# q and k of every head on 64 partitions, the mask as eight rows of the score matmul, residual loads ahead of v's turn

**Profiler page.** How to read it: one execution, slowest core, us unless ns; L and a number is a source line. 1 busy time by engine, 2 the same in 40 slices (tenths; PEclk the granted TensorE clock), 3 DMA queues, 4 the chain that set the end, 5 groups by cost and what they waited for, 6 DMA issues and landing times.

```text
span 1849.5 us, 25241 instructions; the slowest of 8 cores (1810.4 to 1849.5 us)
## 1 busy us (share of the span) xinstructions
PE 1547.6 (84%) x8674; PEld 752.9 (41%) x8832; DVE 774.8 (42%) x1283; ACT 579.2 (31%) x1107; POOL 215.8 (12%) x351
## 2 busy tenths in 40 slices
PE   0687777777767767629999999999999999999998
PEld 0243334333434333314444444444444444444443
DVE  4566566656665646431241332321422313223212
ACT  1465455455545544321111111211121212112110
POOL 1000303030303030330010000100100100001000
PEclk9898889888988879759999999999999999999999
DMA  9575667665756654963020120120110301201101
GB/s 201 99 126 60 172 101 186 89 171 96 176 93 161 75 151 91 312 245 119 13 91 34 35 102 1 58 80 1 69 69 23 113 1 47 91 1 57 57 1 57
DMA packets 114731, 172.26 MB, mean 93 GB/s; under 512 B 71056, under 2 KB 72208, under 8 KB 112912
## 3 DMA queue, kind: packets, MB, share of 16 engines
q1 hardware_dynamic: 105328, 129.21, 25.6%
q0 software_dynamic: 9280, 41.42, 11.7%
HBM read 144.93 MB, written 60.82 MB: 111 GB/s over the span
## 4 chain that ended last, share of the span: by engine, by line
PE 66%; SPq 9%; DVE 7%; DMA 6%; issue 5%; ACT 3%; POOL 2%; another core or an unknown queue 0%; DVEq 0%; ACTq 0%; POOLq 0%
PE ps L616 18%; PE ps L624 18%; PE ps L602 18%; SPq L222 7%; PE ps L435 4%; DMA arena<-x 4%; PE ps L414 2%; DMA v_d<-arena 2%; POOL arena L341 1%; DVE arena L830 1%; SPq L252 1%; ACT arena L679 1%; PE ps L476 1%; PE ps L426 1%; DVE stat L789 1%
## 5 line engine op out<-in xcount | busy, mean ns | idle before, releaser
L616 PE MATMUL ps<-arena 128*128 128x512 bf16 x1504 | 361.4, 380 | 2.9 <-DVE arena L948 1.1
L624 PE MATMUL ps<-arena 128*128 128x512 bf16 x1504 | 360.2, 379 | 1.7
L975 DVE SCALAR_TENSOR_TENSOR arena<-ps,arena 128x512 bf16<-128x512 f32 x192 | 132.6, 691 | 499.0 <-PE ps L624 499.0
L602 PE MATMUL ps<-arena 128*128 128x512 bf16 x1504 | 332.3, 379 | 1.7
L772 ACT ACTIVATE arena<-ps 128x512 bf16<-128x512 f32 x192 | 114.5, 596 | 506.9 <-PE ps L616 506.9
L321 POOL TENSOR_TENSOR stat<-stat,mhalf 128x1 f32<-128x1 f32 x128 | 70.9, 554 | 1407.2 <-DVE stat L795 1406.5
L616 PEld LDWEIGHTS ps<-arena 128*128 128x128 bf16 x1536 | 150.5, 98 | 183.3 <-issue 3.0
L624 PEld LDWEIGHTS ps<-arena 128*128 128x128 bf16 x1536 | 150.4, 98 | 181.8 <-issue 1.0
L602 PEld LDWEIGHTS ps<-arena 128*128 128x128 bf16 x1536 | 149.4, 98 | 176.3
L515 PE MATMUL ps<-arena 128*128 128x512 bf16 x496 | 144.4, 423 | 42.6 <-DVE arena L852 41.8
L679 ACT ACTIVATE arena<-ps,ngmax 128x128 bf16<-128x128 f32 x512 | 141.0, 394 | 60.9 <-DVE ngmax L835 60.6
(11 more groups left out here) (63 smaller groups left out, 1408.2 us busy)
## 6 DMA issues: line engine op xcount, KB each, us to landing
arena<-x SPq DMA_DIRECT2D x64, 512.0 KB, 6.8
arena<-x_d SPq DMA_DIRECT2D x64, 512.0 KB, 4.9
x_d<-arena POOLq DMA_DIRECT2D x32, 512.0 KB, 4.0
y<-arena SPq DMA_DIRECT2D x32, 512.0 KB, 2.6
arena<-arena SPq DMA_DIRECT2D x16, 512.0 KB, 20.0
v_d<-arena SPq DMA_DIRECT2D x8, 1024.0 KB, 4.4
arena<-v_d SPq DMA_DIRECT2D x128, 64.0 KB
arena<-wg_b SPq DMA_DIRECT2D x3, 2048.0 KB, 20.4
```

Source lines behind the costliest of these rows:

```text
L602: mm = e.matmul(ps[:, b, :], hb[:, k, s * 128:(s + 1) * 128], wd[:, k, half * 512:(half + 1) * 512], start=(k == 0), stop=(k == 23))
L616: mm = e.matmul(ps[:, m % 2, :], wg[:, k, m * 128:(m + 1) * 128], xT2[:, k, :], start=(k == 0), stop=(k == 7))
L624: mm = e.matmul(ps[:, 2 + m % 2, :], wu[:, k, m * 128:(m + 1) * 128], xT2[:, k, :], start=(k == 0), stop=(k == 7))
L975: e.scalar_tensor_tensor(hb[:, m, :], ps[:, 2 + m % 2, :], QSCALE, hb[:, m, :], ALU.mult, ALU.mult).then_inc(v_h, 1)
```

**Starting point.**

| what | value |
|---|---|
| time, median of 3 | 1857.5 us |
| profiled execution | 1851.02 us, span 1849.5 us on the slowest core (others from 1810.4) |
| PE busy | 1547.6 us (84%) |
| VectorE, ScalarE, GpSimd busy | 774.8, 579.2, 215.8 us |
| PE's longest idle stretch in tile 6's score stage | 12.08 us, from 647.84 to 659.91 |
| four projection matmuls of a bank, in stride | 1.03 us |
| four exponentials of a bank on ScalarE | 1.14 us |
| each of VectorE's two memsets of q | 3.47 us, at 28.03 and 32.40 |
| feed-forward, 870 to 1849 us | PE busy 965.72 of 979 us |
| GpSimd's first addition of a tile, starts | 187.50, 278.27, 369.93, 462.34, 554.15, 652.82 us |

**Task.**

```python
x = x + layernorm(attn(layernorm(x)))       # x: (4, 8192, 1024) float32
x = x + layernorm(ffn(layernorm(x)))

def attn(x):
    q  = (x @ Wq + bq)                       # 16 heads of 64
    kv = ((x @ Wdown + bdown) @ Wup + bup)   # latent of 256; k and v, 16 heads of 64
    att = softmax(einsum('bthd,btgd->bthg', q, k) / 8)
    return einsum('bthg,btgd->bthd', att, v) @ Wout + bout

def ffn(x):                                  # int32 weights, scale 1/127, hidden 3072
    return (silu(x @ wg.T) * (x @ wu.T)) @ wd.T
```

**Change tried.** q and k of all heads now lie on partitions 0 to 63, even heads in slot 0 and odd heads in slot 1 of the layout (group, slot, head and token). Partitions 64 to 71 hold eight constant rows, loaded once: in q a 1 where the row is the column's token, in k a 0 there and -1e30 elsewhere. The score matmul contracts over 72 partitions and adds the mask in the same pass. The identity matmul with the mask, the two DMA copies of k per tile and the two memsets of q are gone. VectorE reads PSUM partitions 64 to 127 and writes partitions 0 to 63. SP issues the first three residual loads of tile t-1 ahead of v's turn of tile t, and the fourth behind it.

```diff
-            e.dma_start(mask, cb_mask).then_inc(s_const, 16)
+            e.dma_start(region(SB1, "qp")[64:72, :], cb_mask[0]).then_inc(s_const, 16)
+            e.dma_start(region(SB1, "kk")[64:72, :], cb_mask[1]).then_inc(s_const, 16)
...
-            def dup_k(t):
-                e.wait_ge(a_k, 8 * (t + 1))
-                e.dma_start(kk[64:128, 0, :, :], kk[0:64, 0, :, :]).then_inc(s_kd, 16)
-                e.wait_ge(v_k, 8 * (t + 1))
-                e.dma_start(kk[0:64, 1, :, :], kk[64:128, 1, :, :]).then_inc(s_kd, 16)
...
             for t in range(TILES):
+                if t > 0:
+                    for s in range(3):
+                        load_xr(t - 1, s)
                 turn_v(t)
                 if t > 0:
-                    for s in range(SUB):
-                        load_xr(t - 1, s)
+                    load_xr(t - 1, 3)
...
                 if t + 2 < TILES:
                     load_xin(t + 2)
-                if t + 1 < TILES:
-                    dup_k(t + 1)
...
                 if i == 0:
+                    e.wait_ge(a_k, 8 * (t + 1))
+                    e.wait_ge(v_k, 8 * (t + 1))
                     e.wait_ge(a_q, 8 * (t + 1))
                     e.wait_ge(v_q, 8 * (t + 1))
-                    e.wait_ge(s_kd, 32 * (t + 1))
...
-                e.matmul(ps[:, b, :], c_ident, mask, start=True, stop=False)
                 for g in range(4):
                     j = 4 * i + g
-                    mm = e.matmul(ps[:, b, g * 128:(g + 1) * 128], qp[:, j, :, :].rearrange("p r e -> p (r e)"),
-                                  kk[:, :, j, :], start=False, stop=(g == 3))
+                    mm = e.matmul(ps[:, b, g * 128:(g + 1) * 128],
+                                  qp[0:72, j, :, :].rearrange("p r e -> p (r e)"),
+                                  kk[0:72, j, :, :].rearrange("p r e -> p (r e)"), start=True, stop=True)
...
-                    e.activation(heads(kk[0:64, 0], c), by_group(ps[0:64, bank_of_ring[c % 3], :]), AF.Identity,
+                    e.activation(heads(kk[0:64, :, 0, :], c), by_group(ps[0:64, bank_of_ring[c % 3], :]), AF.Identity,
...
-                    e.tensor_scalar_add(heads(kk[64:128, 1], c), by_group(ps[64:128, bank_of_ring[c % 3], :]),
+                    e.tensor_scalar_add(heads(kk[0:64, :, 1, :], c), by_group(ps[64:128, bank_of_ring[c % 3], :]),
...
-                e.tensor_scalar(heads(qp[64:128, :, 1, :], c), by_group(ps[64:128, bank_of_ring[(14 + c) % 3], :]),
+                e.tensor_scalar(heads(qp[0:64, :, 1, :], c), by_group(ps[64:128, bank_of_ring[(14 + c) % 3], :]),
...
-            e.memset(region(SB1, "qp")[64:128, :].rearrange("p (j r e) -> p j r e", j=NG, r=2)[:, :, 0, :], 0.0)
-            e.memset(qp[0:64, :, 1, :], 0.0).then_inc(v_zero, 1)
             e.memset(vz, 0.0).then_inc(v_zero, 1)
```

More of the change, by code:

```diff
@@ L43 @@
                 ("aoT", 8192), ("wo", 16384), ("xm", 8192), ("xr", 12288), ("bv", 4096),
-                ("bout", 4096), ("mask", 1024)):
+                ("bout", 4096)):
     SB1[_nm] = (_off, _b)
@@ L71, in build_program @@
     cb_ones = nc.dram_tensor("cb_ones", [128, 192], BF16, kind="ExternalInput").ap()
-    cb_mask = nc.dram_tensor("cb_mask", [128, 512], BF16, kind="ExternalInput").ap()
+    cb_mask = nc.dram_tensor("cb_mask", [2, 8, NG * 128], BF16, kind="ExternalInput").ap()
     cb_bias = nc.dram_tensor("cb_bias", [128, 18], F32, kind="ExternalInput").ap()
@@ L113, in build_program @@
         qp = region(SB1, "qp").rearrange("p (j r e) -> p j r e", j=NG, r=2)
-        kk = region(SB1, "kk").rearrange("p (r j e) -> p r j e", r=2, j=NG)
+        kk = region(SB1, "kk").rearrange("p (j r e) -> p j r e", j=NG, r=2)
         lat = region(SB1, "lat").rearrange("p (k n) -> p k n", k=2)
@@ L127, in build_program @@
         bout = region(SB1, "bout", F32)
-        mask = region(SB1, "mask")
         wg = region(SB2, "wg").rearrange("p (k n) -> p k n", k=8)
@@ L144, in build_program @@
         s_xin = [sem("xin%d" % i) for i in range(4)]
-        s_kd = sem("kdup")
         s_vs = sem("v_out")
@@ L233, in sp_program @@
             load_xin(1)
-            dup_k(0)
-            e.wait_ge(v_zero, 2)
+            e.wait_ge(v_zero, 1)
             for t in range(TILES):
+                if t > 0:
+                    for s in range(3):
+                        load_xr(t - 1, s)
                 turn_v(t)
                 if t > 0:
-                    for s in range(SUB):
-                        load_xr(t - 1, s)
+                    load_xr(t - 1, 3)
                 if t == TILES - 1:
@@ L518, in project @@
                     mm.then_inc(p_wo, 1)
-            e.wait_ge(s_const, 64)
+            e.wait_ge(s_const, 80)
             xp(0)
@@ L699, in act_program @@
             keys(0, 0, 8)
-            e.wait_ge(v_zero, 1)
             for c in range(8):
@@ L1045 @@
     token = np.arange(128) % 8
-    mask = np.where(token[:, None] == token[None, :], 0.0, -1e30).astype(bfdt)
-    mask = np.ascontiguousarray(np.tile(mask, (1, 4)))
+    mask = np.zeros((2, 8, 128), dtype=bfdt)
+    mask[0] = token[None, :] == np.arange(8)[:, None]
+    mask[1] = np.where(token[None, :] == np.arange(8)[:, None], 0.0, -1e30)
+    mask = np.ascontiguousarray(np.tile(mask, (1, 1, NG)))
     shards = np.split(x, NCORES, axis=0)
```

**Predicted.** PE was taken to bound the unchanged feed-forward part, and a chain of waits through SP the eight attention tiles. The terms together gave about 63 us less, so 1795 us, 1772 to 1824 in eight cases of ten.

**After the run.** The edit saved 3.4% of the run time.

The changed kernel takes 1795.57 us (median, 1795.29 to 1796.18) against 1858.29 us, a ratio of 0.9663 with a 95% interval from 0.9646 to 0.968: 62.7 us less, beside 63 forecast. Some executions on the chip of the experiments had one die at a much lower granted clock; medians and ratios here leave them out.

What follows compares the result with a forecast made beforehand.

Steps and rivals of the forecast that it cites:

- The stall's size: Score stages of the attention tiles: some 36 of 44.1 us of VectorE's waits for GpSimd's addition go with the earlier residual loads.
- PE's restarts: Score stages, seven tiles: PE's slow projection matmuls after standing, with the refill of the banks, 1.5 us each, give 10 us.
- The mask matmul: Score banks: it costs PE 0.21 of 1.30 us, but ScalarE's exponentials take 1.14, so at most 0.15 shows; 10 at most.
- The start: Ahead of VectorE's first copies: two memsets of 3.47 us go, but behind them the start waits for weights; gain 2 us.
- The last tile: Last attention tile: its weight loads move forward with the queue, a gain of 5 us.
- The copies of k: Attention tiles: dropping the DMA copies of k gives DMA time only.
- The counter-case: Attention tiles: early loads and casts slow v's turns by 15 us, k's stride its evictions; gathers gate every tile, about 1866 us.

**Why the prediction was right, and which steps of it missed.**

**The cause.** The gain is the queue order on SP. Before, the residual loads stood behind 16 gathers of v whose issue takes 17.6 to 21.8 us in tiles 1 to 6. GpSimd waited up to 15.50 us for the first load, and as VectorE's third projected block needs the buffer that GpSimd's addition frees, VectorE, ScalarE and PE stood too. With three loads issued ahead of v's turn (the store of v and its gathers) and nothing else changed, the kernel took 1802.08 us, 52 less than the kernel before beside it, and the score stages of tiles 1 to 6 fell from 243.41 to 204.05 us. With the new layout and the loads behind v's turn it took 1847.91 us, and tiles 1 to 6 took 557.18 us against 556.57: no gain in these tiles.

**The stall's size.** Right as a mechanism, and near in size. The forecast took VectorE's waits for GpSimd's addition (36 of 44.1 us) and 10 us for PE's restarts at the lower clock and the refill of the banks. Told apart by tile, 26.1 of the 44.1 us lie in tiles 1 to 6, 7.5 in the last tile and 10.5 behind it, where the loads stay late, so the rows give 33.6 and not 36. The order alone gave 43.9 us in tiles 1 to 6, 39.4 in score stages and 4.5 in dense parts, and 3.5 behind the last store of v. Why the dense parts fell too is open.

**The mask matmul: at most 0.15 us a bank, 10 us.** The two figures don't agree: 0.15 us in each of 16 banks and eight tiles would be 19 us, so the 10 is about half of that bound and isn't worked out from it. Both held as bounds, but 10 was too much as a term of the sum. A bank's pace did fall from 1.30 to 1.09 us where PE sets it. But PE puts a quarter of one block of 128 tokens of the projection behind each bank (a sixteenth of the tile's projection, and not a quarter of it), and VectorE's first three projected blocks now start 6.29 us apart, at 592.54, 598.83 and 605.12 us in one tile; four banks of PE work cost only 4.4 us beside that. With the mask matmul they start 6.51 us apart, so of four such matmuls one shows. From the order alone to the whole change the score stages of six tiles fell by 4.7 us, 0.8 a tile; one more matmul a bank, added to the changed kernel, added 7.0 us to them. Ahead of the first block part of PE's saving is given back by the clock: in that tile the block starts 9.07 us after PE's restart, and 8.92 us with the order alone, where PE has four more matmuls to do. The first banks of the stage, in the changed kernel's timeline:

```profile
583.47 1.86 PE L508 MATMUL ps<-arena 128*128 128x512 bf16 x4 [6.31 <-DVE arena L844]
585.13 0.63 PE L458 MATMUL ps<-arena 72*128 72x128 bf16 x4
585.55 1.91 PE L508 MATMUL ps<-arena 128*128 128x512 bf16 x4
587.26 0.63 PE L458 MATMUL ps<-arena 72*128 72x128 bf16 x4
587.69 1.73 PE L508 MATMUL ps<-arena 128*128 128x512 bf16 x4
589.25 0.39 PE L458 MATMUL ps<-arena 72*128 72x128 bf16 x4
589.48 1.03 PE L508 MATMUL ps<-arena 128*128 128x512 bf16 x4
590.34 0.39 PE L458 MATMUL ps<-arena 72*128 72x128 bf16 x4
```

After 6.31 us without work PE runs at 1.2 GHz until about 589 us: the four projection matmuls from 585.55 to 587.26 take 0.43 us each, and from 589.48 to 590.34 they take 0.22, at 2.4 GHz. In the same tile before, PE was at full pace from 627.79, 3.65 us after its restart at 624.14, where this one needed 5.8. The Trainium skill, page "TensorE: Matmul & The Clock Gate", section "Wait — 56ns, not 53.3ns?", has 426.7 and 215.7 ns from start to start of 512 columns for the two levels; the trace agrees, with 0.43 and 0.22 us.

**The start: 2 us.** This was the wrong step. The forecast said that behind the two memsets (3.47 us each) the start waits for weight loads, so that little of them shows. The chain of waits of the kernel before has one stretch that it gives to no engine and that could be taken for such a wait:

```profile
47.08 7.16 another core or an unknown queue
```

PE's timeline of the same kernel shows what that was: the latent's matmuls, which themselves waited for VectorE.

```profile
45.27 1.01 PE L404 MATMUL ps<-c_ident,arena 128*128 128x128 bf16 x8 [18.35 <-DVE arena L807]
47.47 5.02 PE L414 MATMUL ps<-arena 128*128 128x512 bf16 x16 [1.19 <-DVE arena L807]
```

No weight load is in that chain, so the memsets stood on it in full. VectorE's first copy follows its last statistics by 17.28 us with them and by 8.53 without, 8.75 less. Here are the first copies before and after, and the latent's matmuls after:

```profile
44.40 1.81 DVE L807 COPY arena<-ps 128x1024 bf16<-128x1024 bf16 x3
```
```profile
37.44 1.82 DVE L799 COPY arena<-ps 128x1024 bf16<-128x1024 bf16 x3
```
```profile
40.52 6.49 PE L406 MATMUL ps<-arena 128*128 128x512 bf16 x16 [1.19 <-DVE arena L799]
```

Of these 8.75 us the first store of v shows 5.5 in the two traces: in the changed kernel VectorE's last statistics ended 1.8 us later, with a later block of x, and the latent's matmuls took 6.5 instead of 5.0 us. In the four traces without the memsets of q the first store of v stands at 71.04 to 73.65 us, in the three with two such memsets at 77.87 to 80.50. With two put back into the changed kernel it came 7.55 us later and the kernel took 1805.01 us, 9.4 more. The third memset, of 6.94 us, stands on the chain of the changed kernel still.

**The last tile: 5 us.** Right as a mechanism, somewhat too high. The weight loads moved forward with the queue, from 35.9 to 30.6 us behind the last store of v, and the residual loads behind them by as much. But the first of these took longer to land, in the chain of the kernel before and of the changed one:

```profile
777.42 15.91 DMA arena<-x
```
```profile
719.49 17.61 DMA arena<-x
```

So 3.4 us were gained from the last store of v to the feed-forward part (119.53 to 116.15). GpSimd waited 16.4 us for that load in the changed kernel.

**The copies of k: DMA time only.** Right. With copies of nearly their size (448 KB instead of 512) put back the kernel took 1796.51 us against 1795.57.

**The counter-case: v's gathers become the gate, about 1866 us.** It did not happen. In seven of the eight tiles PE never waited for the gathers. In the last one, where no matmuls of a next tile stand between the scores and the attention, it did, for 3.0 us, where the kernel before has no such wait; with the order alone it waited 2.9 us there. The changed kernel:

```profile
691.35 0.21 PE L483 MATMUL ps<-arena 128*128 128x64 bf16 x1 [2.96 <-DMA arena<-v_d]
```

The total was forecast at 1795 and measured at 1795.57. That closeness is partly luck: the start was put too low by 3.5 us or more, and the mask matmul (10 against 4.7 us in the score stages of six tiles) and the last tile (5 against 3.4) too high, so that the misses partly cancel; and the two profiled executions, from which the terms are read, are 55.6 us apart and not 62.7.

**What to carry to other kernels.**

Where one queue issues both many small transfers and a few large ones, look at what stands behind the small ones: issue first what is needed sooner and whose own wait is long over. The Trainium skill, page "DMA: Bandwidth & Descriptors", section "Issuing engines are not separate DMA queues", calls the time that a sequencer takes to initiate a DMA usually small relative to the DMA itself. No row here gives the landing of a single gather, so that this ratio stays unmeasured; but the issue of all 16 took 21.58 us in one tile, against 8.19 us in which the first residual load behind them landed, and the order was worth 52 us. A faster engine ahead of a late load gained nothing here until the load was moved, and a stretch that the chain of waits gives to an unknown queue has to be looked up in each engine's timeline before it is called a load.

**What the runs showed of the hardware.**

- Fewer matmuls can come with a slower clock. In the score stages of tiles 1 to 6 the mean granted clock was 0.89 to 0.92 with the load order alone and 0.86 with the whole change; with one more matmul a bank added to the changed kernel it was 0.88 to 0.92 again. From the first of these to the second PE's busy time in such a stage fell from about 23.1 to 20.8 us, and the stage by 0.8 us.
- With the order alone the dense parts of tiles 1 to 5 took turns at 52.8 us (clock 0.87) and 50.0 us (0.93), with the same work in each. In the changed kernel all five took 52.1 to 52.2 us at 0.88. So 3 us between two like stretches of this kernel can go with the clock, with nothing changed in the program.
- Added copies of k, 7 MB in all, raised the DMA engines' share in the dense parts of tiles 1 to 5 from 0.74 to 0.76 up to 0.77 to 0.79, and the dense parts of tiles 1 to 6 kept their length (309.47 against 309.58 us).
- SP does not issue like gathers at one pace. In one tile of the kernel before the first four took 0.30 to 0.61 us each and the other twelve 1.38 to 1.90 us; what holds the later ones no run shows.
